# A graph network's layers: where TensorE's waits stand in the edge and node stages

## The diff under test

For node tiles TensorE waits once, ahead of the bias product, for the low half of the tile. Its waits for the centring of the tile two before and for the high half are gone; GpSimd waits for the former ahead of making the low half, beside its wait for the high half. For edge tiles TensorE drops the wait for the two readers of the PSUM buffer and keeps those for the gathered rows and the selection matrix, which VectorE makes after it has waited for these readers of an earlier tile. Ahead of the signal that ends the setup, VectorE now waits for the clearing of the array of node rows.

```diff
             def low(j, c, k):
 
+                pool.wait_ge(t_ok, done(j - 1))
                 pool.wait_ge(hi_ok, done(j + 1))
                 pool.sem_inc(tick, 1)
                 g.tensor_tensor(s_lo[:, k, :, :], agg_t[:, :, bass.ds(c * P, P)], s_hi[:, k, :, :].bitcast(f32),
...
             link(v.tensor_tensor(q0[:, :], scan_q, sum_q, ALU.subtract))
+            dve.wait_ge(h_clear, 16)
             v.engine_nop().then_inc(setup_ok, 1)
...
                         pe.wait_ge(sel_ok, i + L * 2 + k + 1)
                         pe.sem_inc(pe_tick, 1)
-                        pe.wait_ge(ev_ok, done(i + k - GS + 1))
-                        pe.wait_ge(edge_ok, done(i + k - GS + 1))
-                        pe.sem_inc(pe_tick, 1)
                         for b in range(KB):
                             m = mm(ps_a[k % GS][:, b, :], rows[:, k % GS, b * P:(b + 1) * P], sel[:, k % 2, :],
                                    start=True, stop=True)
...
                     for k in range(2):
                         j = base + c
-                        pe.wait_ge(t_ok, done(j + k - 1))
+                        pe.wait_ge(lo_ok, done(j + k + 1))
                         pe.sem_inc(pe_tick, 1)
                         mm(ps_y[k][:, :], ones2[:, :], b_rows[:, :], start=True, stop=False)
-                        pe.wait_ge(hi_ok, done(j + k + 1))
-                        pe.sem_inc(pe_tick, 1)
                         for b in range(KB):
                             mm(ps_y[k][:, :], s_hi[:, k, b, :], w_hi[:, b, :], start=False, stop=False)
                             mm(ps_y[k][:, :], s_hi[:, k, b, :], w_lo[:, b, :], start=False, stop=False)
-                        pe.wait_ge(lo_ok, done(j + k + 1))
-                        pe.sem_inc(pe_tick, 1)
                         for b in range(KB):
                             m = mm(ps_y[k][:, :], s_lo[:, k, b, :], w_hi[:, b, :], start=False, stop=b == KB - 1)
                         m.then_inc(y_ok, 1)
```

## The computation

```python
deg_out = jnp.clip(segment_sum(ones_e, src, n), 1.0)
deg_in = jnp.clip(segment_sum(ones_e, dst, n), 1.0)
norm_out, norm_in = rsqrt(deg_out)[:, None], rsqrt(deg_in)[:, None]
def layer(h, params):
    W, b, g, beta = params
    h = h * norm_out
    agg = segment_sum(h[src], dst, num_segments=n) * norm_in
    out = _layer_norm(agg @ W + b, g, beta)
    return gelu(out, approximate=False), None
h, _ = scan(layer, x, (Ws, bs, ln_g, ln_b))       # 8 layers
return _layernorm(x + h, axis=-1)
```

## Where the time went without the edit

| | before |
|---|---|
| time, median of 3 | 1708.61 us |
| profiled execution, its own time | 1707.68 us |
| its span in the profile | 1705.9 us |
| PE busy | 1159.0 us (68%) |
| DVE busy | 1041.3 us (61%) |
| POOL busy | 930.6 us (55%) |
| ACT busy | 484.7 us (28%) |
| node stage, mean of one: matmul L1243 / L1244 / L1248 | 426 / 400 / 400 ns |
| node stage, mean of one: bias matmul L1239 | 494 ns |
| node stage, VectorE: statistics L881, centring L888, scaling L896 | 691, 751, 1507 ns |
| node stage, GpSimd: low half L472 | 1285 ns |
| edge stage, mean of one: matmul L1223 (x2560), gather L464 (x290, x30) | 306, 957 and 958 ns |
| chain that ended last, by engine | PE 44%, DVE 19%, issue 15%, POOL 7%, ACT 5% |

### Profiler output for the unedited kernel

How to read it: one execution, slowest core, us unless ns; L and a number is a source line. 1 busy time by engine, 2 the same in 40 slices (tenths; PEclk the granted TensorE clock), 3 DMA queues, 4 the chain that set the end, 5 groups by cost and what they waited for, 6 DMA issues and landing times.

```text
span 1705.9 us, 32481 instructions
## 1 busy us (share of the span) xinstructions
PE 1159.0 (68%) x6235; PEld 869.4 (51%) x6236; DVE 1041.3 (61%) x2198; ACT 484.7 (28%) x833; POOL 930.6 (55%) x1093
## 2 busy tenths in 40 slices
PE   7864485795776967957956994789667799970000
PEld 7643143664645646645645664666456666640000
DVE  6644784383473554743844693359733369977998
ACT  4333301232323323323323332333233333320100
POOL 1754003464455554654655574557556556757886
PEclk9755587897988978979989997899899999995555
DMA  0930003415225235144135215421255511229997
GB/s 21 372 118 3 1 1 102 121 71 164 86 88 165 74 107 159 61 132 127 68 129 155 80 74 157 145 92 74 88 165 166 168 59 74 76 91 346 393 391 299
DMA packets 98946, 224.43 MB, mean 132 GB/s; under 512 B 15408, under 2 KB 15408, under 8 KB 98880
## 3 DMA queue, kind: packets, MB, share of 16 engines
q0 software_dynamic: 34432, 104.72, 20.3%
q1 hardware_dynamic: 64448, 119.06, 19.1%
HBM read 137.91 MB, written 85.82 MB: 131 GB/s over the span
## 4 chain that ended last, share of the span: by engine, by line
PE 44%; DVE 19%; issue 15%; POOL 7%; ACT 5%; DVEq 4%; DMA 4%; ACTq 1%; POOLq 0%; SPq 0%
PE ps_a L1223 16%; DVE rows L896 8%; PE ps_y L1243 6%; PE ps_y L1244 5%; PE ps_y L1248 5%; POOL agg_t L521 4%; ACT agg_t L1029 3%; DVE stats L881 3%; DMA rows<-h_rows,slot 3%; POOL rstd L528 3%; PE ps_y L1239 2%; PE ps_a L1135 2%; DVE agg_t L643 2%; ACT agg_t L994 1%; DVEq L843 1%
## 5 line engine op out<-in xcount | busy, mean ns | idle before, releaser
L1223 PE MATMUL ps_a<-sel,rows 128*128 128x128 f32 x2560 | 388.9, 306 | 268.1 <-DMA rows<-h_rows,slot 117.1
L1223 PEld LDWEIGHTS ps_a<-sel,rows 128*128 128x128 f32 x2560 | 347.6, 213 | 311.1 <-issue 307.9
L464 POOL DMA_INDIRECT rows<-h_rows,slot x290 | 277.6, 957 | 265.7 <-issue 137.1
L472 POOL TENSOR_TENSOR s_lo<-agg_t,s_hi 128x512 fp32r<-128x512 f32 x168 | 215.6, 1285 | 218.1 <-ACT s_hi L1034 218.1
L1029 ACT ACTIVATE agg_t<-ps_a 128x508 f32 x320 | 190.7, 596 | 488.1 <-PE ps_a L1223 487.8
L1243 PE MATMUL ps_y<-w_hi,s_hi 128*128 128x512 f32 x672 | 286.2, 426 | 15.5 <-ACT s_hi L1034 15.5
L817 DVE TENSOR_SCALAR sel<-iota,rel,wgt 128x128 f32<-128x128 f32 x336 | 119.3, 357 | 284.8 <-PE ps_a L1223 226.5
L1244 PE MATMUL ps_y<-w_lo,s_hi 128*128 128x512 f32 x672 | 268.8, 400 | 0.0
L896 DVE SCALAR_TENSOR_TENSOR rows<-rows,rstd,bet 128x512 f32<-128x512 f32 x168 | 252.6, 1507 | 0.0
L1039 ACT ACTIVATE rows<-rows 128x512 f32<-128x512 f32 x168 | 105.9, 632 | 372.5 <-DVE rows L896 369.2
L1248 PE MATMUL ps_y<-w_hi,s_lo 128*128 128x512 f32 x672 | 186.8, 400 | 0.0
(11 more groups left out here) (205 smaller groups left out, 1132.7 us busy)
## 6 DMA issues: line engine op xcount, KB each, us to landing
h_rows<-rows SPq DMA_DIRECT2D x168, 256.0 KB, 2.0
h_rows<-agg_t SPq DMA_DIRECT2D x1, 20480.0 KB, 59.3
agg_t<-in_x SPq DMA_DIRECT2D x78, 256.0 KB, 6.1
out<-agg_t SPq DMA_DIRECT2D x78, 256.0 KB, 5.4
w_raw<-in_Ws SPq DMA_DIRECT2D x32, 256.0 KB
rows<-h_rows,slot POOLq DMA_INDIRECT x290, 3.8
rows<-in_ln_g SPq DMA_DIRECT2D x8, 256.0 KB, 3.6
bet<-in_ln_b SPq DMA_DIRECT2D x8, 256.0 KB, 4.3
```

The lines of the kernel that those rows point to most:

```text
L464: g.indirect_dma_start(out=rows[:, k % GS, :], out_offset=None, in_=table[:, :], in_offset=bass.IndirectOffsetOnAxis(ap=slot[:, k:k + 1], ...
L472: g.tensor_tensor(s_lo[:, k, :, :], agg_t[:, :, bass.ds(c * P, P)], s_hi[:, k, :, :].bitcast(f32), ALU.subtract).then_inc(lo_ok, 1)
L1223: m = mm(ps_a[k % GS][:, b, :], rows[:, k % GS, b * P:(b + 1) * P], sel[:, k % 2, :], start=True, stop=True)
```

## Forecast, written ahead of the run

It took TensorE, at 3.41 us a tile, to bound the node stages and gathers to pace the edge stages. 13 + 10 - 12 = +11 us gave about 1719 us; it predicted 1718 us, range 1698 to 1732 us.

## Timing with the edit

Slower: a run takes 2.8% more time than it did.

The changed kernel takes 1755.55 us (median of 8 runs, 1752.41 to 1757.52) against 1707.8 us (8 runs of before, 1704.64 to 1711.85): a ratio of 1.0275, 95% interval 1.0262 to 1.0289. It is 2.75% slower; the forecast was 1718 us with a range of 1698 to 1732 us. The profiled execution took 1758.35 us, with a span of 1756.6 us.

The account below looks back on a forecast made before the run.

Parts of the forecast that it names:

- the ring from product to centring to low half to product: Node stages: centring, signal, low half, signal and TensorE's tile in a circle, 6.85 to 6.95 us for two tiles.
- the pause of 0.3 us beside the two waits inside the tile: TensorE's node tile: about 0.3 us of its 3.41 us is pause around two waits; the saving is not realised.
- up to 0.08 us a tile, I take 10 us: Node stages: each of 168 tiles may lose up to 0.08 us, counted as 10 us of loss.
- VectorE allows no less than 3.5 us: Node tiles: VectorE needs about 3.5 us, its scaling taking 1.78 us when the low half runs beside it.
- The late first product: Start of each node stage: first product about 1.6 us later, eight times, 13 us of loss.
- The edge part: Edge stages: a shorter queue saves 0.1 us after late gathers, at some 120 of 320 tiles, 12 us gained.
- the way to a faster kernel: Edge tiles: three dropped instructions give 0.12 us each, 38 us, against 15 us node loss: 1686 us; faster by over 0.2%: 0.16.

## Review

### Why the prediction was wrong

The main cause of the 2.75%: in the node stages the centring, the low half and TensorE's whole tile now stand one behind the other. GpSimd makes a low half only after the centring of the tile two before, and TensorE starts nothing of a tile before its low half is there. Tiles come 3.67 us apart instead of 3.44 us, 38.1 us over the eight layers (549.8 to 587.9 us). It takes both halves of the change: with the wait for the centring put back at TensorE the distances summed to 554.6 us and the kernel took 1718.75 us, 14.0 us above the kernel before; with GpSimd's new wait alone, and TensorE doing the high half ahead of its wait for the low, they summed to 548.2 us and the kernel took 1699.83 us, 4.9 us under it.

Point by point:

- The direction was right, and so was the mechanism of the ring from product to centring to low half to product. Its size failed. The prediction put TensorE's tile in it at 3.1 us, its 3.41 us less 0.3, on the ground that the pause of 0.3 us beside the two waits inside the tile would go. It did not go: without any wait there, the first high-half weight load still starts 0.40 us after the bias matmul (863.94 to 864.34) with 0.25 us of idle loader ahead of it, as before the change (1460.92 to 1461.32, with 0.25 us), and the tile takes 3.40 us (863.94 to about 867.34). A pause that stood beside a wait was taken for the wait's. This 0.30 us is the largest of the ring's missing terms.
- The low half was put at its old 1.29 us; placed behind the centring, it runs into VectorE's scaling and takes 1.46 us. The signal to GpSimd took 0.35 us instead of 0.27. With those three the ring is 2.02 + 0.35 + 1.46 + 0.14 + 3.40 = 7.37 us for two tiles, where 6.85 to 6.95 us was forecast (its terms, with 2.02 us for product to centring, add up to 6.85; no row gives the upper end). The ring had no slack against 2 x 3.41 us, so every tenth missed in it counted once for every second tile: that is why "up to 0.08 us a tile, I take 10 us" became 0.24 us a tile, 38 us.
- The statement that VectorE allows no less than 3.5 us, since its scaling takes 1.78 us beside the low half, failed for the changed kernel. There the scaling starts first and takes 0.74 us (mean 742 ns, formerly 1507 ns), and VectorE waits for TensorE. It holds for the kernel before, where the prediction had TensorE set the end at 3.41 us: late in the last layer the bias matmuls are 3.50 us apart and start 0.15 us after the centring of the tile two before. It also accounts for the 4.8 us between products that are left with the wait for the centring put back at TensorE: there the scaling takes up to 1.79 us, and the last layer goes at 3.50 to 3.54 us a tile from the twelfth tile on, where the kernel before did so from the 24th.
- The late first product was right in kind: forecast 1.6 us each, 13 us. It was 24.7 us (35.5 to 60.2 us). With 16 added 128-row matmuls that kept TensorE's clock at 1.00 at the stage starts, the first products took 42.5 us, 5.31 us each, against 3.41 us each in the two stages of before (of eight) whose clock stayed up: so the wait alone costs 1.9 us each, 15.2 us. The rest, 9.5 us, went with the granted clock: TensorE stood idle for 3.95 us ahead of the first tile and then had 0.50 in it. Before, the lower clock already cost 35.5 - 8 x 3.41 = 8.2 us at this place; after, it costs 60.2 - 42.5 = 17.7 us. The prediction read one stage whose clock had stayed at 1.00, and took that for all. The Trainium skill, TensorE: Matmul & The Clock Gate, section "HAM oscillation — how this bites in real kernels", tells of a kernel in which a wait for a DMA ahead of each group of matmuls had the group start at the lower level; the trace here agrees for a wait on GpSimd, with 0.50 in the stretch from 824 to 830 us. Idle time is not the whole of it here: with 16 added 2-row matmuls in place of the idle time the clock still fell to 0.50, and the kernel took 1751.73 us.
- The edge part was right in size: 12 us of gain forecast, 13.7 us in the trace, and the kernel with that part alone took 1690.45 us, 14.3 us less than before. That it comes as 0.1 us at some 120 tiles behind late gathers was not shown.
- Two smaller slips: 1708.61 + 11 is 1719.6 us and not the 1718 us given, and the way to a faster kernel set 38 us of gain against 15 us of loss, where the prediction's own loss in the node stages was 13 + 10 = 23 us.

Put together: 12 us gained was nearly right, 13 us for the first products was short by 12 us, and 10 us for the tiles between was short by 28 us. These two are the 40 us by which the difference of the two traces, 50.7 us, exceeds the 11 us forecast; the medians of the runs are 47.7 us apart, 37 us more than forecast.

What stays open: the cause of the 2.1 us at the ends of the node stages (with the edge part alone they grew too, by 3.1 us, so it isn't the node stages' waits), why the loader pauses after the 2-row bias matmul, and whether the rows or the values of the added 128-row matmuls keep the clock up.

### What to carry to other kernels

Before folding several waits into one, ask for each folded wait what work ran between it and the last one: that work hid the latency of the later producer, and here it was nine matmuls a tile. Add up the whole ring between two uses of a buffer, with durations taken where the pieces will lie after the change; if it is within some per cent of twice the present pace, treat it as the new bound. A wait that another wait implies can be dropped for a small gain (14 us over 320 edge tiles), but moving one to a producer puts the producer into the ring. And read the pace at the end of a long stage as well as at its start: an engine that is slower by 0.08 us a tile shows only when the slack between it and the others is used up, here at the 24th tile.

### What the runs showed of the hardware that was not expected

- Which of two overlapping operations of VectorE and GpSimd starts first decides who pays. With the low half first (849.71) the scaling, starting at 849.76, took 1.78 us; with the scaling first (861.91) it took 0.74 us, and the low half, starting at 862.34, took 1.46 instead of 1.29 us. Over the kernel VectorE's scaling went from a mean of 1507 to 742 ns, and GpSimd's low half from 1285 to 1432 ns. The Trainium skill, SBUF — State Buffer, section "Who interferes with whom", says that a VectorE instruction with two SBUF inputs contends with a GpSimd instruction that reads SBUF, and that the order of issue decides who is blocked. The order agrees with the trace. In both cases the later one is prolonged by less than what was left of the earlier: 1.04 us where 1.24 us of the low half was left, and 0.17 us where 0.31 us of the scaling was left.
- Two-row matmuls that filled the gap at the start of the node stages did not keep the clock: 0.50 with TensorE busy throughout. With 128 rows in the same place it stayed at 1.00, and the kernel's ratio to before went from 1.0286 to 1.0175. "Busy" in the profile's rows is therefore not enough to foresee the granted clock.
- A bias matmul of 2 rows is followed by 0.40 us to the next weight load even with no wait behind it, while 128-row matmuls of the same length follow each other in 0.23 us (16 of them took 3.90 us, the last one of these 0.39 us). Sixteen 2-row matmuls in a row at the same clock took 4.00 us, 0.24 us each, so the pause stands at the change from 2 rows to 128 and not behind every 2-row matmul.
